# Local attention layers: where the shifted tokens and the score mask are made

### What is the reference?

```python
def shift_tokens(t):
    a, s = jnp.split(t, 2, -1)
    s = jnp.pad(s, ((0, 0), (1, 0), (0, 0)))[:, :-1]
    return jnp.concatenate([a, s], -1)
...
# windows of 32 queries against 64 keys: the window before and their own
mask = (it < jb) | (it > jb + w) | (jb == -1)
sim = jnp.einsum('bhwie,bhwje->bhwij', bq, bk2) * QK_SCALE
sim = jnp.where(mask, -jnp.finfo(sim.dtype).max, sim)
attn = jax.nn.softmax(sim, -1)
...
def ffn_layer(x, g, bln, W1, b1, W2, b2):
    mu = x.mean(-1, keepdims=True)
    var = ((x - mu) ** 2).mean(-1, keepdims=True)
    xn = (x - mu) / jnp.sqrt(var + 1e-05) * g + bln
    hg = xn @ W1 + b1
    a, gate = jnp.split(hg, 2, -1)
    return a * jax.nn.gelu(gate, approximate=False) @ W2 + b2
```

### What does the change do?

Shifted tokens by DMA, mask by VectorE.

The two shift matmuls of a tile are replaced by two DMAs of the sync engine into a new SBUF buffer xs (127 rows one partition down, and one row from the last row of the tile before). The moments of a tile are taken later in the same round, after the rotation, and the normalization goes from VectorE to ScalarE, as scale and bias with a new negative mean times deviation from GpSimd, whose step comes one round later. The two mask matmuls of an item are replaced by an addition on VectorE from PSUM into a new SBUF buffer ms, and the maximum and the exponentials read ms. The scores' PSUM is free for the next item after that addition, where it was after the exponentials.

```diff
-    Y, SHIFT, NORMALIZE, TURN_N, GATE, GELU, UP, HIDDEN, ADD_B2, Y2 = 13, 14, 15, 16, 17, 17, 18, 17, 16, 18
+    Y, MOMENTS, NORMALIZE, TURN_N, GATE, GELU, UP, HIDDEN, ADD_B2, Y2 = 13, 14, 15, 16, 17, 17, 18, 17, 16, 18
+        ms = m.sb("ms", [P, 2, 2, P])
+        xs = m.sb("xs", [P, 2, D // 2])
+        def shifted_tokens_there(eng, T):
+            eng.wait_ge(s_xs[T % 2], 2 * 16 * (T // 2 + 1))
...
 @block.sync
+            def shift_tokens(T):
+                sp.wait_ge(s["x1_full"], T + 1)
+                moved, k = slice(D // 2, D), T % 2
+                sp.dma_start(xs[1:P, k], x1[0:P - 1, T % 3, moved]).then_inc(s_xs[k], 16)
+                if T + 1 < tiles:
+                    first_of(T + 1)
+            def first_of(T):
+                if T >= 2:
+                    sp.wait_ge(s["fn"], T - 1)
+                before = x1[P - 1:P, (T - 1) % 3, D // 2:D] if T % WT else zeros[P - 1:P, 0:D // 2]
+                sp.dma_start(xs[0:1, T % 2], before).then_inc(s_xs[T % 2], 16)
+            first_of(0)
+            for i in rounds:
+                if is_item(i - V):
+                    shift_values(i - V)
+                if is_tile(i - Y):
+                    shift_tokens((i - Y) // NG)
...
 @block.tensor
 def turn_x(T):
-                if T * NG + X - NORMALIZE >= 0:
-                    pe.wait_ge(s["fn"], (T * NG + X - SHIFT) // NG + 1)
 def score(n):
                 if n:
-                    pe.wait_ge(s["probs"], n)
-                for c in range(2):
-                    pe.matmul(psS[:, c, 0:P], identb[:], masks[:, int(t > 0)], start=True, stop=False, skip_group_check=True)
+                    pe.wait_ge(s["masked"], n)
...
-                                   start=False, stop=True, skip_group_check=True)
+                                   start=True, stop=True, skip_group_check=True)
-            def shift_tokens(T):
-                pe.wait_ge(s["x1_full"], T + 1)
-                if T:
-                    pe.wait_ge(s["hidden"], T)
-                mm = pe.matmul(pshift, shift[:], x1[:, T % 3, D // 2:D], start=True, stop=(T % WT == 0))
-                if T % WT:
-                    mm = pe.matmul(pshift, last[P - 32:P, :], x1[P - 32:P, (T - 1) % 3, D // 2:D], start=False, stop=True)
-                mm.then_inc(s["shifted"], 1)
...
 @block.scalar
 def exponentials(n):
-                    e = act.activation(pr[:, n % PR, c, keys], psS[:, c, keys], ACT.Exp, bias=nmax[:, n % 2, c, f:f + 1])
+                    e = act.activation(pr[:, n % PR, c, keys], ms[:, n % 2, c, keys], ACT.Exp, bias=nmax[:, n % 2, c, f:f + 1])
+            def normalize(T):
+                shifted_tokens_there(act, T)
+                act.wait_ge(s["f_nmr"], T + 1)
+                if T:
+                    act.wait_ge(s["fnT_ps"], T)
+                act.activation(fn[:, 0:D // 2], x1[:, T % 3, 0:D // 2], ACT.Identity, bias=nmr[:], scale=rstd[:])
+                act.activation(fn[:, D // 2:D], xs[:, T % 2], ACT.Identity, bias=nmr[:], scale=rstd[:]).then_inc(s["fn"], 1)
 for i in rounds:
                 if is_item(i - TURN_QK):
                     evacuate_qkT(i - TURN_QK)
+                if is_tile(i - NORMALIZE):
+                    normalize((i - NORMALIZE) // NG)
...
 @block.vector
 def maxima(n):
-                dve.tensor_reduce(nmax[:, n % 2], psS[:, :, 0:P].rearrange("p c (f k) -> p c f k", f=2),
+                T, u, t, b = place(n)
+                mask = masks[:, int(t > 0)].rearrange("p (a k) -> p a k", a=1).broadcast_to([P, 2, P])
+                dve.tensor_tensor(ms[:, n % 2], psS[:, :, 0:P], mask, ALU.add).then_inc(s["masked"], 1)
+                dve.wait_ge(s["masked"], n + 1)
+                dve.tensor_reduce(nmax[:, n % 2], ms[:, n % 2].rearrange("p c (f k) -> p c f k", f=2),
                                   AX.X, ALU.max, negate=True).then_inc(s["maxes"], 1)
 def moments(T):
                 dve.wait_ge(s["x1_full"], T + 1)
-                dve.bn_stats(stats[:, 0], x1[:, T % 3, 0:D // 2])
-                dve.wait_ge(s["shifted"], T + 1)
-                dve.bn_stats(stats[:, 1], pshift).then_inc(s["f_stats"], 1)
+                dve.bn_stats(stats[:, 0], x1[:, T % 3, 0:D // 2]).then_inc(s["f_stats"], 1)
+                shifted_tokens_there(dve, T)
+                dve.bn_stats(stats[:, 1], xs[:, T % 2]).then_inc(s["f_stats"], 1)
...
-            def normalize(T):
-                dve.wait_ge(s["f_rstd"], T + 1)
-                for src, f in ((x1[:, T % 3, 0:D // 2], slice(0, D // 2)), (pshift, slice(D // 2, D))):
-                    f = dve.scalar_tensor_tensor(fn[:, f], src, mv[:, 0:1], rstd[:].broadcast_to([P, D // 2]),
-                                                 ALU.subtract, ALU.mult)
-                f.then_inc(s["fn"], 1)
 for i in rounds:
-                if is_tile(i - NORMALIZE):
-                    normalize((i - NORMALIZE) // NG)
...
-                if is_tile(i - SHIFT):
-                    moments((i - SHIFT) // NG)
...
                     tables((i + TABLES) // LN)
+                if is_tile(i - MOMENTS):
+                    moments((i - MOMENTS) // NG)
                 if is_item(i - MAXIMA):
                     maxima(i - MAXIMA)
...
 @block.gpsimd
 def deviation(T):
                 pool.tensor_tensor(rstd[:], vr[:], half[:], ALU.pow).then_inc(s["f_rstd"], 1)
+                pool.wait_ge(s["f_rstd"], T + 1)
+                pool.tensor_scalar(nmr[:], mv[:, 0:1], rstd[:], -1.0, ALU.mult, ALU.mult).then_inc(s["f_nmr"], 1)
 for i in rounds:
-                if is_tile(i - SHIFT):
-                    deviation((i - SHIFT) // NG)
+                if is_tile(i - NORMALIZE):
+                    deviation((i - NORMALIZE) // NG)
```

More of the change, by code:

```diff
@@ L303, in __init__ @@
         self.rot0 = tile("w_rot0", [P, WT, 2, 2 * WD])
-        self.masks, self.identb = tile("w_masks", [P, 2, P], BF16), tile("w_identb", [P, P], BF16)
-        self.shift, self.last = tile("w_shift", [P, P]), tile("w_last", [P, P])
+        self.masks = tile("w_masks", [P, 2, P], BF16)
         self.w = w
@@ L311, in loads @@
             [(self.scales[:, 0].rearrange("p j c -> p (j c)"), w["scales"][0].broadcast_to([P, 4 * WD])),
-             (self.rot0[:], w["rot"]), (self.masks[:], w["wmask"]), (self.identb[:], w["identb"]),
-             (self.shift[:], w["shift"]), (self.last[:], w["last"])]
+             (self.rot0[:], w["rot"]), (self.masks[:], w["wmask"])]
 def windowed_layers(nc, XF, ident, w, held):
@@ L331, in windowed_layers @@
         m = Memory(nc, ctx, "w_")
-        wqkv, scales, rot0, masks, identb = held.wqkv, held.scales, held.rot0, held.masks, held.identb
-        shift, last = held.shift, held.last
+        wqkv, scales, rot0, masks = held.wqkv, held.scales, held.rot0, held.masks
         wo = m.sb("wo", [P, 2, INNER // P, D])
@@ L360, in windowed_layers @@
         stats, mv = m.sb("stats", [P, 2, 6]), m.sb("mv", [P, 2])
-        vr, rstd = m.sb("vr", [P, 1]), m.sb("rstd", [P, 1])
+        vr, rstd, nmr = m.sb("vr", [P, 1]), m.sb("rstd", [P, 1]), m.sb("nmr", [P, 1])
+        xs = m.sb("xs", [P, 2, D // 2])
         fn, fnT = m.sb("fn", [P, D]), m.sb("fnT", [P, P])
@@ L366, in windowed_layers @@
         psS, psO = m.ps("psS", [P, 2, 512]), m.ps("psO", [P, 2, 512])
-        px, py, pshift, pfnT, pgate = psF[:, 0:P], psF[:, 0:P], psF[:, 0:D // 2], psF[:, 0:P], psF
+        px, py, pfnT, pgate = psF[:, 0:P], psF[:, 0:P], psF[:, 0:P], psF
         py2 = psO[:, 1, 3 * P:4 * P]
@@ L372, in windowed_layers @@
         names = """const weights0 weights1 ffn0 ffn1 tables x_ps xsT_sb qk_full v_full squares v_sb rotated norms
-            clamped logs guess gg xgg corr rinv qk_added qk_rot qkT qkT_sb scores maxes probs zs rz scaled prT_ps prT_sb pv
-            oT_sb y x1_full x1b shifted f_stats f_mv f_var f_rstd fn fnT_ps fnT_sb gate gelu up hidden y2 x2_full""".split()
+            clamped logs guess gg xgg corr rinv qk_added qk_rot qkT qkT_sb scores masked maxes probs zs rz scaled prT_ps prT_sb pv
+            oT_sb y x1_full x1b f_stats f_mv f_var f_rstd f_nmr fn fnT_ps fnT_sb gate gelu up hidden y2 x2_full""".split()
         s = {n: m.sem(n) for n in names}
@@ L377, in windowed_layers @@
         s_vs = [m.sem(f"vs{k}") for k in range(VS)]
+        s_xs = [m.sem(f"xs{k}") for k in range(2)]
         block = ctx.enter_context(nc.Block())
@@ L425, in _, with shift_values @@
             sp.wait_ge(s["const"], 4)
-            for n in range(items):
+            def shift_values(n):
                 T, u, t, b = place(n)
@@ L578, in _ @@
                     project(i - QK)
-                if is_tile(i - SHIFT):
-                    shift_tokens((i - SHIFT) // NG)
                 if is_tile(i - Y2):
@@ L758, in add_y @@
                 dve.wait_ge(s["y"], T + 1)
-                if T >= 2:
-                    dve.wait_ge(s["shifted"], T - 1)
                 if T >= 3:
@@ L766, in moments @@
                 dve.wait_ge(s["x1_full"], T + 1)
```

(25 more changed lines are left out.)

### What does the profiler show before the change?

The page is one execution under the profiler, slowest core; times in us unless marked ns, Lnnn a source line. Parts: engine busy times, 40 slices in busy tenths (PEclk is TensorE's granted clock), DMA queues, the critical chain, the costliest instruction groups (busy, mean ns, idle before and its releaser), DMA issues. The chain is left out here.

```text
span 1375.8 us, 43233 instructions; the slowest of 8 cores (1362.5 to 1375.8 us)
## 1 busy us (share of the span) xinstructions
PE 1119.7 (81%) x16917; PEld 784.8 (57%) x16917; DVE 982.7 (71%) x2489; ACT 763.1 (55%) x1823; POOL 550.2 (40%) x907
## 2 busy tenths in 40 slices
PE   3746758589995813799997799989989999999985
PEld 1524537356653601466664476767767777777764
DVE  4379998677760574588883687878878878978851
ACT  1122322267663101577772477768867878778862
POOL 2123340111111010000000687868867878868850
PEclk9878869699997766799997799999999999999995
DMA  8231000000000001623311312112122122111100
GB/s 228 67 85 42 1 1 2 19 4 5 5 4 21 1 0 59 156 82 105 113 58 35 107 33 79 33 59 80 33 59 79 34 59 83 45 47 30 34 26 11
DMA packets 51205, 69.53 MB, mean 51 GB/s; under 512 B 12656, under 2 KB 42874, under 8 KB 50060
## 3 DMA queue, kind: packets, MB, share of 16 engines
q1 hardware_dynamic: 45436, 53.82, 13.9%
q10 hardware_dynamic: 5568, 12.95, 3.0%
HBM read 46.58 MB, written 4.13 MB: 37 GB/s over the span
## 5 line engine op out<-in xcount | busy, mean ns | idle before, releaser
L845 POOL TENSOR_TENSOR w_turned<-w_tc,w_tsn 128x512 f32<-128x512 f32 x120 | 152.7, 1273 | 8.3 <-DVE w_tsn L720 8.2
L457 PE MATMUL w_psQK<-w_wqkv,w_xsT 128*128 128x512 f32 x240 | 129.6, 623 | 9.7 <-DVE w_tsn L720 9.0
L1341 ACT ACTIVATE a_prT<-a_psE 128x512 f32<-128x512 f32 (+1 forms) x192 | 100.9, 579 | 63.6 <-PE a_psE L1184 62.5
L630 ACT ACTIVATE w_pr<-w_psS,w_nmax 128x64 f32<-128x64 f32 x480 | 111.3, 314 | 44.2 <-DVE w_nmax L735 41.2
L873 POOL TENSOR_TENSOR w_qk<-w_turned,w_rn 128x512 f32<-128x512 f32 x120 | 128.0, 1067 | 8.0
L1615 DVE CUSTOM_DVE_ANT_0 c_z<-c_ps,c_bt 128x1024 f32<-128x1024 f32 x80 | 97.1, 1215 | 13.5 <-DMA c_bt<-bias 13.3
L1589 ACT ACTIVATE c_pr<-c_z,c_nmax 128x1024 f32<-128x1024 f32 x80 | 91.2, 1141 | 25.1 <-DVE c_nmax L1615 24.8
L742 DVE TENSOR_REDUCE w_zs<-w_pr 128x4 f32<-128x256 f32 x120 | 49.3, 411 | 69.9 <-ACT w_pr L630 69.7
L717 DVE TENSOR_TENSOR w_tc<-w_psQK,w_rot 128x512 f32<-128x512 f32 x120 | 81.9, 682 | 16.1 <-ACT w_sq L598 15.6
L598 ACT ACTIVATE w_sq<-w_psQK 128x512 f32<-128x512 f32 x120 | 72.1, 601 | 37.9 <-PE w_psQK L457 36.7
L828 POOL MEMSET w_qkT<- 128x512 f32 x1 | 0.5, 524 | 224.2 <-POOLq L74 224.2
(11 more groups left out here) (348 smaller groups left out, 2963.0 us busy)
## 6 DMA issues: line engine op xcount, KB each, us to landing
c_bt<-bias SPq DMA_DIRECT2D x16, 768.0 KB
w_vs<-w_v SPq DMA_DIRECT2D x120, 96.0 KB, 2.1
w_wqkv<-Wqkv_dram ACTq DMA_DIRECT2D x4, 1536.0 KB, 7.9
w_vs<-w_v SPq DMA_DIRECT2D x96, 32.0 KB, 1.9
V<-x_dram SPq DMA_DIRECT2D x4, 512.0 KB, 6.8
ln_w1T<-e_w1T_dram SPq DMA_DIRECT2D x1, 2048.0 KB
ln_w<-e_w_dram SPq DMA_DIRECT2D x1, 2048.0 KB
qst<-a_rows SPq DMA_DIRECT2D x128, 2.2 KB
```

What stands on the lines that cost most here:

```text
L457: pe.matmul(psQK[:], xsT[:, WIN + t * P:WIN + (t + 1) * P], wqkv[:, b, u, 0:2 * GW], start=True, stop=True)\
L630: e = act.activation(pr[:, n % PR, c, keys], psS[:, c, keys], ACT.Exp, bias=nmax[:, n % 2, c, f:f + 1])
L845: pool.tensor_tensor(turned[:, n % 3], tc[:, n % 2].rearrange(flat), tsn[:, n % 2].rearrange(flat), ALU.add)\
L1341: act.activation(prT[:, j % 2, u, 0:width], psE[n % BANKS][:, 0:width], ACT.Exp).then_inc(s["probs"], 1)
```

### How long did it take before?

| | before |
|---|---|
| time, median of 3 runs (us) | 1377.3 (1375.52 to 1377.95) |
| profiled execution, its own time (us) | 1377.61 |
| span of the slowest core, core 7 (us) | 1375.8 |
| spans of the 8 cores (us) | 1362.5 to 1375.8 |
| PE busy over the span (us, share) | 1119.7 (81%) |
| DVE | 982.7 (71%) |
| ACT | 763.1 (55%) |
| POOL | 550.2 (40%) |

### Did it help?

The edit cost 4.6% of the run time.

| | before | after |
|---|---|---|
| time, median of 4 runs (us) | 1377.62 | 1439.11 |
| span of the slowest core of the profiled execution (us) | 1375.8 | 1435.1 |
| granted clock, mean of that core | 0.892 | 0.871 |
| PE busy over the span (us) | 1119.7 | 1125.2 |
| DVE | 982.7 | 1004.6 |

The ratio is 1.0462, 95% interval 1.0411 to 1.0513: 61.5 us slower, 2.0 us for each of the 30 tiles.

The account below looks back on a forecast made before the run. VectorE and its loop partner were to bound the kernel: 1.35 us a tile lost against about 1 us won and shorter waits, a gain of 0.2 us a tile, 6 us over 30 tiles, so 1371 us, range 1345 to 1393.

Parts of the forecast that it names:

- TensorE as the first limit: TensorE, busy 79.0 of 80 us mid-layer, looks like the limit; relief alone would give 35 to 45 us, not expected.
- VectorE become the limit: VectorE ends near 16.5 us a tile and becomes the limit together with its partner in a loop.
- The addition in the loop: On VectorE ahead of the maximum, 0.41 us an item; makes the loop about 3.9 us, 1.35 us a tile.
- The round with GELU: GELU's round hides the addition, as VectorE waits there for ScalarE; no size given.
- its loop: Rotation, maximum, exponentials, squares, next rotation; closed without slack in the round shown, 3.44 us.
- What the normalization gives back: The normalization leaves VectorE in one of the three rounds of a tile without GELU, about 1 us won.
- shorter waits of VectorE for TensorE: VectorE's waits for TensorE get shorter; no size of its own, part of the net gain of 0.2 us a tile.
- The other side, as named: Loop grows, ScalarE waiting for GpSimd's deviation returns VectorE's saving: 0.5 us a tile more, 1392 us; slower had chance 0.36.
- The copy by DMA: The copies of the shifted tokens should land within a round; nothing was counted for them.

### Why was the prediction wrong?

Measured were 1439.1 us, against a forecast of 1371 and a range that ended at 1393.

**The main cause.** The normalization of the tile, moved from VectorE to ScalarE, stands on a path to TensorE's next projection. With the change complete but the normalization left out (neither its 0.8 us of work nor its wait for GpSimd on ScalarE) the kernel took 1387.8 us, so 51 of the 61.5 us hang on that step. (That kernel does the normalization nowhere: the 51 us are the price of having it on ScalarE, not the difference to having it on VectorE.) Cut each tile's time into four steps, from the squares of one item to those of the next. Without the normalization the step from a tile's last item to the next tile's first is shorter by 1.20 us on the mean and the one behind it by 0.49, which makes the 51 us over 30 tiles; the other two hardly differ.

It costs in two ways. At full clock the step from tile to tile is 4.39 us instead of 3.75, times 30 tiles about 19 us. And it gives TensorE a second pause in that step, 0.76 us shortly after one of 0.86. In 15 of 24 tiles the granted clock in the step is then 0.69 to 0.80, a mix of the levels 2.4 and 1.2 GHz. This makes the step 5.35 us and the next one 6.78 instead of 6.35: 1.4 us in such a tile, over 15/24 of 30 tiles about 26 us. The two make 45 of the 51. The Trainium skill (TensorE: Matmul & The Clock Gate, What's actually happening) says that "the default state is throttled, and activity releases the throttle"; the trace agrees in direction, as the clock fell during the second pause or shortly behind it and stayed at 1.00 in all 24 steps of the kernel without it.

**TensorE as the first limit: right that relief would not pay.** The prediction read 79.0 us busy out of 80 and did not count the mask and shift matmuls as a gain. Taking them out did not pay: with the mask alone moved the kernel was slower, and the same mask matmuls put back into the changed kernel, unused, did not slow it (1431.2 us). Nor did VectorE become the limit, as forecast: it was busy 76.6 of 100 us in the changed kernel. Whether TensorE had set the pace of the kernel before was not tested by itself.

**The addition in the loop: right mechanism, somewhat too large.** The prediction put 0.45 us into three of four rounds, 1.35 us a tile. With the mask moved alone the kernel took 1399.4 us, 21 us more, 0.7 us a tile. The round with GELU hid it, as said. Of the other three, two grew by 0.44 and 0.23 us on the mean, and the third did not. The prediction had taken its loop from a single round, in which squares follow squares after 3.52 us. That is the shortest kind, 4 of the 24 that lead from tile to tile; the three rounds without GELU mostly take 3.68, 4.80 and 3.91 us, and so are not all closed by that loop. Inside the loop is also a term that was missed: an exponential takes 0.336 us from SBUF and 0.314 from PSUM, four in a row 1.07 against 0.93 us.

**What the normalization gives back: the step that failed.** The prediction took about 1 us a tile as won, because VectorE loses that work, and charged ScalarE nothing for it. To reach a gain of 0.2 us a tile from 1.35 lost and 1 won it also needed 0.55 us from shorter waits of VectorE for TensorE, a term with no row behind it. With the shift and the normalization moved alone the kernel took 1402.3 us, 24 us more: the step before the normalization won 0.24 us (4.71 to 4.47, and the other steps won 0.1 us or less), and the one with it lost 0.74 (3.91 to 4.65). TensorE waited 0.88 us in that step for the attention output, which ScalarE emptied only behind the normalization, and the deviation on GpSimd comes a round later than before. ScalarE got only 60 more instructions (1823 to 1883), but they were on the path.

**The other side, as named: right direction, a quarter of the size.** The prediction named a wait of ScalarE for GpSimd's deviation, ahead of the normalization, as the way to a slower kernel, with 0.5 us a tile and 1392 us. It was 2.0 us a tile. By its own terms, 1.35 lost, nothing won and 0.55 from shorter waits, it would have been 0.8 us a tile and 1401 us. What it had not priced is the pause of TensorE and the clock behind it, and that two halves which cost 21 and 24 us alone cost 61.5 together. The steps from tile to tile of all eight cores show how the halves meet. TensorE paused longer than 0.3 us nowhere in them in the kernel before, at most once with the mask alone (0.5 us) and nearly always once with the shift alone (0.9 us), and the clock fell in 0, 0 and 6 of 192. With both it paused twice, 1.6 us in all, and the clock fell in 112. The mask matmuls had filled part of the time of the first pause: put back unused, they left 1.2 us of pauses, and the clock fell in 58.

**The copy by DMA: right for the changed kernel.** VectorE waited for it 0.6 us in 400. But the copy forces the order. With moments, deviation and normalization in their old places on VectorE the kernel took 1469.6 us, as VectorE waited 1.8 us in each tile for the copy to land (32.6 us in 18 tiles).

**What stays open.** Moved behind the evacuations within ScalarE's round, the normalization still cost nearly all (1431.9 us), since TensorE then waited 0.85 us for its result. So its exact place in that round explains little. TensorE's two pauses made 1.7 us there, and the clock fell in 73 of 192 steps and not in 112, so the length of the pauses alone does not tell how often it falls. Wait (0.34 us) and work (0.8 us) were not taken apart. Why the clock fell in some tiles and not in others with the same pauses wasn't settled either. The price of the clock rests on comparing such tiles of one kernel, not on a kernel that holds it up.

### What carries over to other kernels?

Ask of an operation that is moved off a busy engine who waits for what its new engine does next; a half-idle engine can still hold the path. Price a new pause of TensorE by the clock too, since the same matmuls behind it may run at half speed. And when two parts of a change are each slower, they can cost more than their sum where both open pauses on the same engine: here one pause of 0.9 us left the clock up, and two with 1.6 us together did not in more than half of the tiles.

### What was not expected of the hardware?

- Two pauses of TensorE as short as 0.86 and 0.76 us, with 0.63 us of matmuls between them, were followed by a lower granted clock: the step had TensorE busy 3.73 of 5.35 us at 0.76. At another tile the same two pauses left it at 1.00. With one of these pauses alone (0.84 us, in the kernel without the normalization) it fell in 1 of 192 steps on the eight cores.
- Exponentials on 128x64 took 0.336 us from SBUF and 0.314 us from PSUM, the same output and bias.
- The normalization of 128x64 took 0.44 and 0.43 us on ScalarE. On VectorE, in the kernel before, the second half, read from PSUM, took 0.27 us and the first half, read from SBUF, 0.87 us on the mean of 950 to 1350 us. The memory alone is not the reason: with the normalization back on VectorE and both halves read from SBUF, the second again took 0.27 us and the first 0.59. What stretches the first is open.
- The instruction that waited for the copy of 127 rows by one partition and its single row started 1.9 us after the second issue had ended, though source and target are the same SBUF.
